# A transformer block on one core: weights laid out on the host, output halves packed for the projection, and part of each output's normalisation on GpSimd

## Chip, core and metric

One core of a Trainium2 chip runs the whole block. The time is device microseconds for one execution, the median of several runs; the profile shows one more execution. Four compute engines work beside each other, each in its own order, and wait for each other by semaphores: TensorE (PE; PEld is its weight load), VectorE (DVE), ScalarE (ACT) and GpSimd (POOL). SyncE (SP) issues most DMAs. TensorE's clock has two levels, 1.2 and 2.4 GHz; the profile gives the share of the upper one that was granted.

## The reference

For one sequence of 1024 tokens with 256 channels (cut to what matters; 16 heads of 16, of which 8 channels are "low"; 8 experts of width 128, the best two per token):

```python
xn = (x - mean(x)) / sqrt(var(x) + 1e-5)
fused = xn @ W_attn.T                       # Q_std, K_std, V, Q_low, K_low
ws, wr = sqrt(clip(w_std, 1e-8)), sqrt(clip(w_rec, 1e-8))        # one per head
Qf = concat(ws * Q_std, where(w_rec > 0.1, wr * K_low, ws * Q_low))
Kf = concat(ws * K_std, where(w_rec > 0.1, wr * Q_low, ws * K_low))
attn = softmax(causal(Qf @ Kf.T / 4)) @ V @ W_proj.T
probs = softmax((norm_w * xn * rsqrt(mean(xn * xn) + 1e-6)) @ router_w.T)
cw = the two largest of probs, divided by their sum, zero elsewhere
ffn = 4 * sum over e of cw[:, e] * ((silu(xn @ gate_w[e]) * (xn @ up_w[e])) @ down_w[e])
out = x + attn + ffn
```

## The kernel before, in words

Every float32 matrix product of the block but the value product is made of three: an operand is split into a high half in TensorE's short float32 format and a low half that holds the rest, and high x high, low x high and high x low are summed (`SPLIT3`). ScalarE usually makes the high half from PSUM, VectorE the low half by a subtraction; where both operands are in SBUF, GpSimd subtracts. Each engine's program is written out by hand in its order, and the semaphore counts fix what runs ahead of what.

*Preparation* (lines 294 to 776). SyncE loads the input in pairs of token tiles, then the attention weights, two pairs of experts and the output weights, 25 DMAs before it turns to the head stacks; ScalarE's queue loads the last input pair and the small tensors. VectorE measures, gathers and normalises the tokens (`measure`, `gather`, `deviations`, `norm`, lines 629 to 654), and from the middle on computes the heads' coefficients (`pick_coefs`, `weigh`). The list `PREP` (line 273) is the order of TensorE's units and of all who follow them: x (transposes of the input), wv and wqk (transposes of the value and the query and key weights, which lie row by row in DRAM), v (values, with the router's logits as eight more columns), qk (queries and keys), cw (transposes of the routing weights) and proj (transposes of the output weights). The query and key weights are first combined by coefficient, by ScalarE (line 551) and VectorE (`combine_weights`). The routing runs on VectorE between the qk units (`route_first` to `route_third`, lines 701 to 727). GpSimd clears the head stacks in between (lines 439 to 447) and then makes the first experts' low halves. SyncE waits for the stacks and the low halves of the queries (line 361), issues six stack loads of group 0 and then broadcasts the first routing weights (`spread_weight`, line 353).

*Mixture* (lines 837 to 850 for VectorE). Sixteen units of an expert by half of the tokens: gate and up products on TensorE, the activation on ScalarE and VectorE, GpSimd's weighing (line 462) and low half (line 467), the down product two units later. Between them run the score rows of group 0, of which VectorE takes maxima.

*Attention* (from line 858). Four groups of four heads; per group twelve units `ATTU`: four for the first half of the queries, eight for the second. In each unit TensorE computes four score blocks (line 1067), ScalarE exponentiates them (line 598), GpSimd zeroes what is not causal on diagonal units (`keep_causal`, line 472), and TensorE multiplies by the values one unit later (`values`, line 1070). Between the score blocks stand score rows for the maxima of the next group (`row_scores`, line 997), of which VectorE takes row maxima (`row_max`, line 802); three PSUM banks go round for them, so a late maximum holds TensorE. At the ninth unit the maxima are joined and turned (lines 817 to 834). At the end of a half, ScalarE copies the output with its row sums out of PSUM (line 587). Output m (0 to 7, two per group) is normalised two units later by VectorE in `normalise(m)`: transpose, reciprocal, multiplication, transpose back, high half (lines 869 to 887), with row maxima put between the steps; GpSimd makes the low half two units after that (`low_output`, line 480), but the last one is VectorE's (line 890).

*Projection* (`project`, line 1088). In the last group's units 8 to 11, TensorE multiplies the finished outputs by the output weights, three matmuls per token tile and group, 96 in all; the last group's second half comes behind the last value product. VectorE adds the result to the input and the mixture, and SyncE stores it.

## Time and profile before

| what | value |
|---|---|
| time, median of 3 runs | 272.15 us (272.06 to 275.17) |
| profiled execution: its time, its span | 276.67 us, 274.9 us |
| granted TensorE clock, mean | 0.969 |
| busy: TensorE, VectorE, ScalarE, GpSimd | 243.1, 184.6, 119.5, 114.9 us |
| chain that ended last, by engine | TensorE 50%, VectorE 24%, ScalarE 10% |
| DMA | 18,581 packets, 18.28 MB |

The span runs from the first to the last instruction; the execution's time holds 1.8 us around it. Busy time of an engine is an average over stages that have different limits. The chain is followed back from the last instruction, at each step to what released it. A matmul's end is modelled, and matmuls overlap in the pipeline, so a busy TensorE isn't one at its peak. In rows of a timeline, the bracket at the end gives the engine's idle time just before and who ended it.

### The profile page before, as it was taken

Reading aid. Unit: us, or ns where it says so; the run is one execution under the profiler, and the core shown is the slowest. Engines: PE = TensorE matmul, PEld = TensorE weight load, DVE = VectorE, ACT = ScalarE, POOL = GpSimd, SP = SyncE. Lnnn points to the kernel's source line nnn. Section 1 sums busy time; section 2 is a strip of 40 time slices with the busy share of each in tenths; the row PEclk is TensorE's granted clock in tenths of the full one; section 3 lists DMA queues with packets and bytes.
Section 4 is the critical chain, followed back from the end, with each engine's and each line's share of the span. In section 5 each row is a group of like instructions: output and inputs, shape, how many; then the busy total and the mean of one; then the engine's idle time right before and its main releaser. Section 6 shows DMA issues by size and latency. Waiting matters only on the chain.

```text
span 274.9 us, 4191 instructions
## 1 busy us (share of the span) xinstructions
PE 243.1 (88%) x1414; PEld 166.3 (60%) x1414; DVE 184.6 (67%) x542; ACT 119.5 (43%) x273; POOL 114.9 (42%) x148
## 2 busy tenths in 40 slices
PE   7569989999999997997799899998999899869944
PEld 2339867878788885886365555555545444466803
DVE  1998676478768767677689989999899903301032
ACT  1228644220230220100476666765757698705330
POOL 8146801857566676335723335350033504421000
PEclk9689999999999999999899999999999999979997
DMA  5577039979950211100394006900000000001002
GB/s 159 171 190 174 0 60 218 248 131 134 144 154 30 76 41 38 44 2 1 35 141 56 3 2 98 134 2 7 0 0 2 0 6 0 4 0 49 30 0 76
DMA packets 18581, 18.28 MB, mean 67 GB/s; under 512 B 6512, under 2 KB 15736, under 8 KB 17792
## 3 DMA queue, kind: packets, MB, share of 16 engines
q1 hardware_dynamic: 17680, 17.70, 31.5%
q10 hardware_dynamic: 880, 0.32, 0.5%
q8 instruction: 11, 0.18, 0.3%
q14 instruction: 10, 0.08, 0.1%
HBM read 10.51 MB, written 1.08 MB: 42 GB/s over the span
## 4 chain that ended last, share of the span: by engine, by line
PE 50%; DVE 24%; ACT 10%; issue 5%; POOL 4%; DMA 4%; SPq 2%; ACTq 0%
PE banks L997 10%; PE banks L1019 9%; PE banks L1083 8%; PE banks L1067 8%; ACT prob L598 6%; DVE banks L813 6%; PE banks L1098 6%; PE banks L1031 5%; DMA xs<-in_L_attn_x 2%; POOL act_t L462 2%; ACT oraw L587 2%; PE banks L969 2%; DVE mx L808 2%; DVE onrm L884 2%; DVE oturn L869 2%
## 5 line engine op out<-in xcount | busy, mean ns | idle before, releaser
L598 ACT ACTIVATE prob<-banks 128x512 f32<-128x512 f32 (+3 forms) x192 | 80.7, 500 | 55.0 <-PE banks L1067 54.3
L997 PE MATMUL banks<-k_stack,q_stack 128*128 128x512 f32 (+3 forms) x192 | 63.5, 364 | 4.2 <-DVE mx L813 2.1
L1067 PE MATMUL banks<-q_stack,k_stack 128*128 128x512 f32 (+3 forms) x192 | 62.5, 371 | 1.2 <-DVE xs L856 0.9
L813 DVE CUSTOM_DVE_ANT_0 banks<-banks,mask_w 128x128 f32<-128x128 f32 (+3 forms) x128 | 59.7, 513 | 2.6 <-PE banks L997 2.1
L477 POOL TENSOR_SCALAR_AFFINE_SELECT prob<-prob 128x256 f32<-128x256 f32 x64 | 26.5, 424 | 68.4 <-ACT prob L598 68.3
L1067 PEld LDWEIGHTS banks<-q_stack,k_stack 128*128 128x128 f32 x192 | 35.0, 191 | 30.1 <-ACT prob L598 18.5
L997 PEld LDWEIGHTS banks<-k_stack,q_stack 128*128 128x128 f32 x192 | 35.3, 189 | 16.1 <-DVE mx L813 6.5
L808 DVE TENSOR_REDUCE mx<-banks 128x1 f32<-128x512 f32 x64 | 41.2, 683 | 4.5 <-PE banks L997 4.3
L1083 PE MATMUL banks<-prob,v_aug 128*32 128x512 f32 (+3 forms) x384 | 41.8, 507 | 2.3 <-ACT prob L598 1.5
L467 POOL TENSOR_TENSOR act_lo<-act_t,act_hi 128x512 fp32r<-128x512 f32 x15 | 19.3, 1289 | 28.8 <-DVE act_hi L796 28.8
L580 ACT ACTIVATE act_t<-banks 128x512 f32<-128x512 f32 x16 | 9.6, 599 | 48.9 <-PE banks L1019 48.9
L462 POOL TENSOR_TENSOR act_t<-act_t,cwb 128x512 f32<-128x512 f32 x16 | 20.7, 1292 | 12.9 <-DMA cwb<-cw_scratch 12.9
L1019 PE MATMUL banks<-xnT_hi,gate_up_hi 128*128 128x512 f32 x64 | 25.8, 402 | 0.2
L1019 PE MATMUL banks<-xnT_lo,gate_up_hi 128*128 128x512 f32 x64 | 25.3, 395 | 0.0
L1019 PE MATMUL banks<-xnT_hi,gate_up_lo 128*128 128x512 f32 x64 | 25.2, 394 | 0.0
L782 DVE SCALAR_TENSOR_TENSOR act_t<-act_t,banks 128x512 f32<-128x512 f32 x16 | 11.0, 688 | 21.2 <-ACT act_t L580 21.2
L869 DVE STREAM_TRANSPOSE oturn<-oraw 128x512 f32<-128x512 f32 x8 | 5.7, 712 | 27.7 <-ACT oraw L587 27.7
L1031 PE MATMUL banks<-down_hi,act_hi 128*128 128x256 f32 x64 | 18.2, 284 | 0.6 <-DVE act_lo L799 0.6
L1031 PE MATMUL banks<-down_lo,act_hi 128*128 128x256 f32 x64 | 18.1, 283 | 0.0
L1031 PE MATMUL banks<-down_hi,act_lo 128*128 128x256 f32 x64 | 18.1, 282 | 0.0
L813 DVE DVE_READ_ACCUMULATOR2_ANT mx<- 128x1 f32 x128 | 17.9, 140 | 0.0
L1083 PEld LDWEIGHTS banks<-prob,v_aug 128*32 128x32 f32 x384 | 7.8, 108 | 14.3 <-ACT prob L598 6.8
(165 smaller groups left out, 361.2 us busy)
## 6 DMA issues: line engine op xcount, KB each, us to landing
cwb<-cw_scratch SPq DMA_DIRECT2D x16, 256.0 KB, 4.3
q_stack<-qT_hi SPq DMA_DIRECT2D x16, 128.0 KB, 4.6
k_stack<-kT_hi SPq DMA_DIRECT2D x16, 128.0 KB, 5.3
eraw<-in_L_ffn_gate_w SPq DMA_DIRECT2D x8, 128.0 KB, 3.9
eraw<-in_L_ffn_up_w SPq DMA_DIRECT2D x8, 128.0 KB, 4.1
eraw<-in_L_ffn_down_w SPq DMA_DIRECT2D x4, 256.0 KB, 6.0
xs<-in_L_attn_x SPq DMA_DIRECT2D x1, 1024.0 KB, 6.2
q_stack<-qT_lo SPq DMA_DIRECT2D x8, 128.0 KB, 5.1
```

The costliest lines, as they stand in the source:

```text
L462: pool.tensor_tensor(act_t[f % 3][:, :], act_t[f % 3][:, :], cwb[f % 3][:, :], ALU.mult).then_inc(act_w, 1)
L467: pool.tensor_tensor(act_s[f % 2][1][:, :], act_t[f % 3][:, :], act_s[f % 2][0][:, :], ALU.subtract).then_inc(act_lo, 1)
L477: pool.affine_select(out=part, in_=part, compare_op=ALU.is_ge, fill=0.0, base=0, pattern=[[0, 2], [1, P]], channel_multiplier=-1).then_inc ...
L598: nc.scalar.activation(prob[n % 3][:, hh, 0:w], STB[hh][:, wc - w:wc], ACT.Exp, scale=SCORE_SCALE).then_inc(p_done, 1)
L808: ins = nc.vector.tensor_reduce(mx[g % 2][:, piece, slot(heads[0]), qt:qt + 1], max_bank(g, i)[:, 0:w], AX, ALU.max)
L813: ins = nc.vector.tensor_tensor_reduce(src, src, mask_w[:, HALF - w:HALF], 1.0, MASKED, ALU.add, ALU.max, mx[g % 2][:, piece, slot(hh), qt ...
L997: ins = nc.tensor.matmul(max_bank(g, i)[:, j * wc:(j + 1) * wc], qst[g % 3][:, slot(hh), qt * P:(qt + 1) * P], kst[g % 3][:, hh // 2, k0:k ...
L1019: ins = nc.tensor.matmul(b[:, :], egu[e % 2][a][:, at + c * P:at + (c + 1) * P], xnT[z][:, c, hf * HALF:(hf + 1) * HALF], start=(c == 0 an ...
L1031: ins = nc.tensor.matmul(MIXB[tt // 2][:, (tt % 2) * C:(tt % 2 + 1) * C], act_s[f % 2][a][:, t * P:(t + 1) * P], edn[e % 3][z][:, :], star ...
L1067: nc.tensor.matmul(STB[hh][:, 0:wc], kst[g % 3][:, hh // 2, kt * P:(kt + 1) * P], qst[g % 3][:, slot(hh), q0 + w - wc:q0 + w], start=True, ...
L1083: ins = nc.tensor.matmul(PVB[hh * PAD:(hh + 1) * PAD, q0 - hf * HALF:HALF], vaug[:, kt, g * GH + hh, :], prob[n % 3][:, hh, 0:w], start=(k ...
L1098: ins = nc.tensor.matmul(OUTB[b][:, (tt % 2) * C:(tt % 2 + 1) * C], o_s[a][g][:, tt * P:(tt + 1) * P], projT[z][:, g, :], start=(g == 0 an ...
```

## The change

The host now reorders and transposes all weights and the input (`layouts`), so that each tensor is one DMA with long rows, and the transposes wv, wqk and proj leave `PREP`; the output is reordered on the host as well. The heads' coefficients come as one small tensor, broadcast over partitions, and are computed ahead of the second input pair. GpSimd multiplies the query, key and router weights by coefficients and makes all weights' low halves, ScalarE the high ones; the clearing of the second stacks moves behind the first experts. For the projection, an output's high and low halves lie side by side in the 32 rows of a head (`ohl`), the output weights are repeated for both, and the third product is made of weights that a factor (`top_half`) zeroes on the low rows; so there are two matmuls where there were three. For outputs 0 to 5, multiplication, copy of the high half and subtraction run on GpSimd three units after the half's end (`weigh_output`), VectorE transposes back one unit later (`turn_back`), and GpSimd places the result one after that (`place_output`). Outputs 6 and 7 stay with VectorE throughout.

```diff
-        PREP = [("x", c, 0) for c in range(CC)] + [("wv", c) for c in range(CC)] + [("x", c, 1) for c in range(CC)] \
-            + [("v", t) for t in range(TT - 2)] + [("wqk", c) for c in range(CC)] + [("v", t) for t in (TT - 2, TT - 1)] \
+        PREP = [("x", c, hf) for hf in range(2) for c in range(CC)] + [("v", t) for t in range(TT)] \
             + [("qk", b, hf) for b in (0, 1, 2) for hf in range(2)] + [("cw", hf) for hf in range(2)] \
-            + [("qk", 3, hf) for hf in range(2)] + [("proj", c) for c in range(CC)]
+            + [("qk", 3, hf) for hf in range(2)]
...
-        FIRST_SPLITS = (("wqk", 1), ("v", 7))
+        FIRST_SPLITS = (("v", 5), ("v", 7))
...
             def load_experts(i):
                 if i >= 2:
                     sp.wait_ge(ew_lo, 2 * (i - 1))
...
...
+                sp.dma_start(eraw[:, 2 * i % 4:2 * i % 4 + 2, :], w_exp[:, 2 * i:2 * i + 2, :]).then_inc(exp_in[i], 16)
...
             load_experts(0)
             load_experts(1)
-            sp.wait_ge(wpad_set, 1)
-            for c in range(CC):
-                sp.dma_start(wpad[:, c, :, 0:HD], w_proj[c * P:(c + 1) * P, :].rearrange("p (h d) -> p h d", h=H)).then_inc(wproj_in, 16)
...
+            pool.wait_ge(wvr_in, 16)
+            pool.wait_ge(few_in, 16)
+            pool.tensor_tensor(wvr_raw[:, :, C:C + E], wvr_raw[:, :, C:C + E],
+                               few[:, 2 * H:].unsqueeze(2).broadcast_to([P, CC, E]), ALU.mult).then_inc(wv_set, 1)
+            pool.wait_ge(wv_hi, 1)
+            pool.tensor_tensor(wT[1][:, :, 2 * C:], wvr_raw[:, :, :], wT[0][:, :, 2 * C:], ALU.subtract).then_inc(wv_lo, 1)
...
+            def spread_heads(v, n):
+                return v.unsqueeze(1).unsqueeze(3).broadcast_to([P, n, H, R])
...
+            pool.wait_ge(wqk_in, 16)
+            pool.wait_ge(scale_set, 3)
+            swapped = act_t[2][:, :].rearrange("p (c k h d) -> p c k h d", c=CC, k=2, h=H)
+            low_part = [wqk_raw[:, c, :].rearrange("p (k h r d) -> p k h r d", k=2, h=H, r=2)[:, :, :, 1, :] for c in range(CC)]
+            std_part = [wqk_raw[:, c, :].rearrange("p (k h r d) -> p k h r d", k=2, h=H, r=2)[:, :, :, 0, :] for c in range(CC)]
+            made = [act_t[c][:, :].rearrange("p (k h r d) -> p k h r d", k=2, h=H, r=2) for c in range(CC)]
+            for c in range(CC):
+                pool.tensor_tensor(made[c][:, :, :, 0, :], std_part[c], spread_heads(k_std, 2), ALU.mult)
+                pool.tensor_tensor(made[c][:, :, :, 1, :], low_part[c], spread_heads(k_low[:, :], 2), ALU.mult)
+                for kind in range(2):
+                    ins = pool.tensor_tensor(swapped[:, c, kind], low_part[c][:, 1 - kind],
+                                             k_swap[:, :].unsqueeze(2).broadcast_to([P, H, R]), ALU.mult)
+                ins.then_inc(weff_step, 1)
+                pool.wait_ge(weff_step, c + 1)
+                pool.tensor_tensor(made[c][:, :, :, 1, :], made[c][:, :, :, 1, :], swapped[:, c], ALU.add).then_inc(weff_done, 1)
+            for c in range(CC):
+                pool.wait_ge(wqk_hi, c + 1)
+                pool.tensor_tensor(wT[1][:, c, 0:2 * C], act_t[c][:, :], wT[0][:, c, 0:2 * C], ALU.subtract).then_inc(wqk_lo, 1)
             for k in range(4):
-                pool.wait_ge(prep_lo, lows(k) if k < 3 else lows(LAST_X))
                 ins = pool.memset(qst[0][:, k, :].bitcast(F32), 0.0)
             ins.then_inc(stack_set, 1)
-            for k in range(4):
-                pool.wait_ge(weff_done, k + 1)
-                pool.memset(qst[1][:, k, :].bitcast(F32), 0.0)
-            pool.wait_ge(prep_lo, lows(LAST_V))
-            ones_stack(1)
...
+            for k in range(4):
+                pool.memset(qst[1][:, k, :].bitcast(F32), 0.0)
+            ones_stack(1)
+            for c in range(2):
+                pool.wait_ge(pj_hi, c + 1)
+                part = slice(2 * c, 2 * c + 2)
+                pool.tensor_tensor(pj_raw[:, part, :], pj_raw[:, part, :], projT[0][:, part, :], ALU.subtract).then_inc(pj_rest, 1)
             for f, (e, hf) in enumerate(MIXU):
...
+            def weigh_output(m):
+                turned = oturn[:, :].rearrange("p (q d) -> p q d", d=PAD)
+                halves = ohl[:, :].rearrange("p (q d) -> p q d", d=PAD)
+                pool.wait_ge(o_step, 5 * m + 1)
+                pool.tensor_tensor(turned[:, :, 0:HD], turned[:, :, 0:HD],
+                                   osum[:, :].unsqueeze(2).broadcast_to([P, HALF // PAD, HD]),
+                                   ALU.mult).then_inc(o_step, 1)
+                pool.wait_ge(o_step, 5 * m + 2)
+                pool.tensor_copy(halves[:, :, 0:HD], turned[:, :, 0:HD]).then_inc(o_step, 1)
+                pool.wait_ge(o_step, 5 * m + 3)
+                pool.tensor_tensor(halves[:, :, HD:PAD], turned[:, :, 0:HD], halves[:, :, 0:HD],
+                                   ALU.subtract).then_inc(o_step, 1)
...
+            def place_output(m):
...
-                                   o_s[0][g][:, hf * HALF:(hf + 1) * HALF], ALU.subtract).then_inc(o_lo, 1)
+                pool.wait_ge(o_step, 5 * m + 5)
+                if m == 4:
+                    pool.wait_ge(stack_in[3], 16 * STACK_DMAS)
+                pool.tensor_copy(o_s[g][:, hf * HALF:(hf + 1) * HALF], onrm[m % 2][:, :]).then_inc(o_done, 1)
...
+                if n >= 3 and (n - 3) % NATT in HALF_ENDS and half_of(n - 3) < 2 * G - 2:
+                    weigh_output(half_of(n - 3))
+                if n >= 5 and (n - 5) % NATT in HALF_ENDS and half_of(n - 5) < 2 * G - 2:
+                    place_output(half_of(n - 5))
...
             act.wait_ge(clip_done, 1)
-            nc.scalar.activation(wroot[:, :, :], wclip[:, :, :], ACT.Sqrt).then_inc(wroot_done, 1)
+            nc.scalar.activation(wroot[:, :], wclip[:, :], ACT.Sqrt).then_inc(wroot_done, 1)
+            act.wait_ge(var_done, 1)
+            nc.scalar.activation(root[:, 0:4], veps[:, 0:4], ACT.Sqrt).then_inc(root_done, 1)
+            act.wait_ge(wv_set, 1)
+            nc.scalar.activation(wT[0][:, :, 2 * C:], wvr_raw[:, :, :], ACT.Copy).then_inc(wv_hi, 1)
+            act.wait_ge(var_done, 2)
+            nc.scalar.activation(root[:, 4:8], veps[:, 4:8], ACT.Sqrt).then_inc(root_done, 1)
...
-                                             scale=s2[:, k % 2:k % 2 + 1]).then_inc(weff_low, 1)
+                    for c in range(CC):
+                        act.wait_ge(weff_done, c + 1)
+                        nc.scalar.activation(wT[0][:, c, 0:2 * C], act_t[c][:, :], ACT.Copy).then_inc(wqk_hi, 1)
...
+                    c = u[2]
+                    act.wait_ge(wproj_in, 16)
+                    nc.scalar.activation(projT[0][:, 2 * c:2 * c + 2, :], pj_raw[:, 2 * c:2 * c + 2, :], ACT.Copy).then_inc(pj_hi, 1)
...
+                if f in (2, 3):
+                    part = slice(2 * f - 4, 2 * f - 2)
+                    act.wait_ge(pj_rest, f - 1)
+                    act.wait_ge(top_set, 1)
+                    nc.scalar.activation(projT[1][:, part, :], pj_raw[:, part, :], ACT.Copy,
+                                         scale=top_half[:, :]).then_inc(pj_lo, 1)
...
+            clip_coefs()
             measure(0)
+            dve.wait_ge(consts, 3)
+            nc.vector.tensor_reduce(top_half[:, :], identf[:, :].rearrange("p (h d) -> p h d", h=GH)[:, :, 0:HD],
+                                    mybir.AxisListType.XY, ALU.add).then_inc(top_set, 1)
+            weigh()
             chain(measure(1))
...
                 dve.wait_ge(o_out, m + 1)
                 nc.vector.transpose(oturn[:, :], oraw[b][:, :]).then_inc(o_turn, 1)
...
                 meanwhile()
-                dve.wait_ge(o_step, 3 * m + 1)
+                if m < 2 * G - 2:
+                    while maxima:
+                        meanwhile()
+                    return
...
                 nc.vector.tensor_tensor(turned[:, :, 0:HD], turned[:, :, 0:HD],
                                         osum[:, :].unsqueeze(2).broadcast_to([P, HALF // PAD, HD]),
                                         ALU.mult).then_inc(o_step, 1)
                 meanwhile()
-                dve.wait_ge(o_step, 3 * m + 2)
+                dve.wait_ge(o_step, 5 * m + 2)
+                nc.vector.tensor_copy(halves[:, :, 0:HD], turned[:, :, 0:HD]).then_inc(o_step, 1)
+                meanwhile()
+                dve.wait_ge(o_step, 5 * m + 3)
+                nc.vector.tensor_tensor(halves[:, :, HD:PAD], turned[:, :, 0:HD], halves[:, :, 0:HD],
+                                        ALU.subtract).then_inc(o_step, 1)
...
                 if m >= 2:
-                    dve.wait_ge(o_lo, m - 1)
-                if m == 4:
-                    dve.wait_ge(stack_in[3], 16 * STACK_DMAS)
-                nc.vector.transpose(onrm[b][:, :], oturn[:, :]).then_inc(o_step, 1)
-                meanwhile()
-                dve.wait_ge(o_step, 3 * m + 3)
-                nc.vector.tensor_copy(o_s[0][m // 2][:, cols], onrm[b][:, :]).then_inc(o_hi, 1)
-                if m == 2 * G - 1:
-                    dve.wait_ge(o_hi, m + 1)
-                    nc.vector.tensor_tensor(o_s[1][m // 2][:, cols], onrm[b][:, :], o_s[0][m // 2][:, cols],
-                                            ALU.subtract).then_inc(o_lo, 1)
+                    dve.wait_ge(o_done, m - 1)
+                nc.vector.transpose(onrm[b][:, :], ohl[:, :].bitcast(F32)).then_inc(o_step, 1)
+                if m >= 2 * G - 2:
+                    dve.wait_ge(o_step, 5 * m + 5)
+                    nc.vector.tensor_copy(o_s[m // 2][:, cols], onrm[b][:, :]).then_inc(o_done, 1)
...
+            def turn_back(m):
+                dve.wait_ge(o_step, 5 * m + 4)
+                if m >= 2:
+                    dve.wait_ge(o_done, m - 1)
+                nc.vector.transpose(onrm[m % 2][:, :], ohl[:, :].bitcast(F32)).then_inc(o_step, 1)
...
+                    if n >= 4 and (n - 4) % NATT in HALF_ENDS and half_of(n - 4) < 2 * G - 2:
+                        turn_back(half_of(n - 4))
...
             pe.wait_ge(warm_set, 1)
-            keep_warm(13)
+            keep_warm(20)
...
             def project(b, groups):
                 if groups[0] == 0:
+                    pe.wait_ge(pj_lo, 2)
                     pe.wait_ge(max_used, G * NMAX)
...
-                pe.wait_ge(o_lo, 2 * groups[-1] + b // 2 + 1)
+                pe.wait_ge(o_done, 2 * groups[-1] + b // 2 + 1)
...
                     for tt in (2 * b, 2 * b + 1):
-                        for n, (a, z) in enumerate(SPLIT3):
+                        for z in range(2):
                             ins = nc.tensor.matmul(OUTB[b][:, (tt % 2) * C:(tt % 2 + 1) * C],
-                                                   o_s[a][g][:, tt * P:(tt + 1) * P], projT[z][:, g, :],
-                                                   start=(g == 0 and n == 0 and tt % 2 == 0), stop=(g == G - 1 and n == 2),
+                                                   o_s[g][:, tt * P:(tt + 1) * P], projT[z][:, g, :],
+                                                   start=(g == 0 and z == 0 and tt % 2 == 0), stop=(g == G - 1 and z == 1),
```

## Rows read from the trace of the kernel before

**Rows 1.** Chain of waits in order of time, preparation: start us, us, engine, tile, line.

```profile
15.11 1.28 DVE xnT_lo L768 x2
...
19.88 4.67 PE banks L969 x36
...
27.29 1.64 PE banks L957 x6
...
37.06 0.61 DVE qT_lo L768
...
42.26 4.21 DMA cwb<-cw_scratch
```

**Rows 2.** Busy us by stretch: length, PE, PEld, DVE, ACT, POOL, clock, DMA share, GB/s.

```profile
167.50:187.20 19.70, 17.95 (x120) 9.90 (x120) 18.30 (x48) 13.12 (x34) 8.34 (x16) 1.00 0.59 82
...
220.00:241.00 21.00, 19.79 (x133) 8.88 (x132) 5.61 (x12) 17.94 (x46) 6.76 (x14) 1.00 0.01 3
...
243.10:247.60 4.50, 4.50 (x25) 4.50 (x26) 0.00 (x0) 0.00 (x0) 0.00 (x0) 0.62 0.00 0
247.60:261.90 14.30, 14.30 (x105) 10.20 (x105) 1.37 (x2) 6.77 (x14) 0.81 (x2) 1.00 0.11 38
```

**Rows 3.** TensorE's timeline: three matmuls and the idle time ahead of each.

```profile
171.91 0.50 PE L997 MATMUL banks<-k_stack,q_stack 128*128 128x256 f32 x2 [0.49 <-DVE mx L808]
...
187.23 0.28 PE L1005 MATMUL banks<-identf,mx 128*32 128x128 f32 x1 [0.82 <-DVE mx L821]
...
243.07 0.36 PE L1098 MATMUL banks<-projT_hi,xnT_hi 128*128 128x256 f32 x1 [2.11 <-POOL kT_lo L484]
```

**Rows 4.** Chain of waits in order of time, from 243 us on: the projection.

```profile
243.07 4.56 PE banks L1098 x24
...
249.37 3.07 PE banks L1098 x24
...
268.66 2.94 PE banks L1098 x12
```

**Rows 5.** VectorE's timeline, preparation.

```profile
6.79 0.75 DVE L633 BATCH_NORM_STATS2 stats<-xs 128x6 f32<-128x256 f32 x2 [1.76 <-DMA xs<-in_L_attn_x]
...
9.40 0.16 DVE L627 SCALAR_TENSOR_TENSOR rstd<-root,quot 128x4 f32<-128x4 f32 x1
...
16.56 1.16 DVE L765 CAST wT_hi<-rwf 128x8 fp32r<-128x8 f32 x1
...
30.43 0.66 DVE L704 TENSOR_TENSOR lg<-lg,top 128x64 f32<-128x64 f32 x1
...
32.09 0.96 DVE L708 TENSOR_TENSOR hot<-pri,top 128x64 f32<-128x64 f32 x1
...
33.69 0.21 DVE L713 SCALAR_TENSOR_TENSOR lg<-hot,lg 128x64 f32<-128x64 f32 x1
```

**Rows 6.** GpSimd's timeline, preparation.

```profile
15.85 1.84 POOL L441 MEMSET q_stack<- 128x1024 f32 x2 [7.01 <-DVE xnT_lo L768]
...
29.71 1.30 POOL L452 TENSOR_TENSOR gate_up_lo<-eraw,gate_up_hi 128x512 fp32r<-128x512 f32 x1
30.98 0.73 POOL L453 TENSOR_TENSOR down_lo<-eraw,down_hi 128x256 fp32r<-128x256 f32 x1
```

**Rows 7.** Groups of instructions by line: two of GpSimd.

```profile
L477 POOL TENSOR_SCALAR_AFFINE_SELECT prob<-prob 128x256 f32<-128x256 f32 x64 | 26.5, 424 | 68.4 <-ACT prob L598 68.3
...
L433 POOL TENSOR_TENSOR wpick<-wrow,hot 128x16 f32<-128x16 f32 x4 | 0.8, 221 | 1.1 <-DMA wrow<-in_L_attn_w_rec 1.1
```

**Rows 8.** VectorE's timeline around the normalisation of an output.

```profile
179.54 0.42 DVE L875 TENSOR_TENSOR oturn<-oturn,osum 128x256 f32<-128x256 f32 x1
...
180.75 0.43 DVE L887 CAST xnT_hi<-onrm 128x512 fp32r<-128x512 f32 x1
...
184.26 0.70 DVE L813 CUSTOM_DVE_ANT_0 banks<-banks,mask_w 128x512 f32<-128x512 f32 x1 [0.21 <-PE banks L997]
```

**Rows 9.** GpSimd's timeline, group 3: the causal mask of the fourth unit, second half.

```profile
233.81 0.41 POOL L477 TENSOR_SCALAR_AFFINE_SELECT prob<-prob 128x256 f32<-128x256 f32 x1 [0.36 <-ACT prob L598]
```

More of the change, by code:

```diff
@@ L163, with block_kernel @@
 MAX_BANK = max_banks()
[L166 removed]
+def block_kernel(nc, x, small, w_qk, w_vr, w_pj, w_exp, out):
     with ExitStack() as ctx:
@@ L216, in block_kernel @@
             act_t = [eb(f"act_t{b}", [P, HALF]) for b in range(3)]
-            weff = [act_t[k // 2][:, (k % 2) * C:(k % 2 + 1) * C] for k in range(4)]
             act_s = [[eb(f"act_{n}{b}", [P, HALF], F32R) for n in ("hi", "lo")] for b in range(2)]
@@ L1137 @@
     arrays, args = {}, []
-    for name in _INS:
-        a = np.ascontiguousarray(inputs[name])
+    for name, a in layouts(*(np.asarray(inputs[n]) for n in _INS)).items():
+        a = np.ascontiguousarray(a)
         arrays[f"in_{name}"] = a
         args.append(nc.dram_tensor(f"in_{name}", a.shape, mybir.dt.from_np(a.dtype), kind="ExternalInput").ap())
-    out = nc.dram_tensor("out_y", [1, T, C], F32, kind="ExternalOutput")
+    out = nc.dram_tensor("out_y", [P, TT, C], F32, kind="ExternalOutput")
     block_kernel(nc, *args, out.ap())
     r = run_bass_kernel_spmd(nc, [arrays], core_ids=[0])
-    return r.results[0]["out_y"]
+    return r.results[0]["out_y"].transpose(1, 0, 2).reshape(1, T, C)
```

205 lines of the change are left out of this document (66 added, 139 removed).

## The prediction

> **What bounds the kernel now.** I read the page's slices first, then the chain of waits in order of time, then the busy time of each stretch, and last the timelines of single engines where the chain changes hands. Three stretches matter, each with its own limit.
>
> The preparation (0 to 46 us). From 15 us the chain goes [rows 1]: the low halves of the transposed input on VectorE (15.11, two of them, to 16.39), a stretch in which VectorE works on the turned value weights, the value matmuls (19.88), the first query matmuls (27.29), the routing on VectorE up to the last query low half (37.06 to 37.67), then SyncE's queue, which issues six stack loads before the first weight broadcast (42.26), whose landing at 46.47 lets GpSimd weigh the first expert's activations. TensorE is at the experts a little earlier, but needs that GpSimd work soon, so this chain, not TensorE's own, dates the mixture.
>
> Head groups 0 to 2 (130 to 220 us). TensorE looks full, but in the second group's 19.7 us from 167.5 on VectorE is busy 18.30 [rows 2], and TensorE is held by it: 0.49 us at 171.91 and 0.82 at 187.23 as shown, more in truth since a matmul's modelled tail overlaps the gap [rows 3]. From each group's second unit to the turn of its successor's maxima, VectorE sets the pace.
>
> The last group and the projection (220 to 275 us). From 220 to 241 ScalarE is busy 17.94 of 21.0 [rows 2]. Then TensorE idles 2.11 us until 243.07 for GpSimd's low half of output 6 [rows 3], and the projection runs: 24, 24, 18, 18 and at the very end 12 matmuls [rows 4] (the two of 18 are left out there). After that wait the granted clock is 0.62 for 4.5 us, the average of both levels; from 247.6 it is 1.00 [rows 2]. A projection matmul takes 3.07/24 = 0.13 us at the upper level, 4.56/24 = 0.19 in the first block, 2.94/12 = 0.245 in the last, which is again near the lower level.
>
> **The change, part by part.** All terms are against the profiled execution, 276.67 us (its span of 274.9 and 1.8 around it); the median of the runs is 272.15, 4.5 lower, and I carry the difference over to it unchanged.
>
> *Last group and projection.* Packing the high and low half of an output side by side makes 64 projection matmuls out of 96. Output 6 is finished on VectorE with no GpSimd step, and by the durations of its steps now that ends at about 240.9, when TensorE is ready: the wait of 2.1 us goes. Without it I see no reason for the clock to drop, so the first block is 16 x 0.13 = 2.05 instead of 4.56: -2.5. The second is 16 x 0.13: -1.0. The third and fourth have 12 of 18 each, so 6 x 0.13 less, twice: -1.55. The last is 8 of 12 at the low level: -1.0. VectorE's last chain before it swaps a 512-wide subtraction for a copy and a subtraction of 256: nothing. TensorE stays the limit here, as ScalarE is busy only 6.77 of 14.3 [rows 2]. Against it: GpSimd's three new steps for output 5 stand in its queue ahead of the causal mask of the fourth unit, whose second half (233.81 to 234.22) [rows 9] now releases that unit's value product. Three steps of together 2.0 us (below) delay that mask by 1.2, of which ScalarE's running exponentials hide two thirds: +0.4. Sum: -2.1 - 2.5 - 1.0 - 1.55 - 1.0 + 0.4 = -7.8. If the clock falls all the same and GpSimd delays more, -6.5; with no delay, -8.2.
>
> *Head groups 0 to 2.* Of every output VectorE loses the multiplication (0.42) and the cast (0.43) [rows 8], 0.85; the transpose back is only moved two units later and stays between the same turns. Six outputs are concerned, but the sixth falls into group 3, where VectorE has time: 5 x 0.85 = 4.25 is the upper end. It is not had in full: where VectorE runs ahead it meets TensorE, as at 184.26, where it waited 0.21 already [rows 8]; I take off 0.25 per output for that. And the moved transpose waits for GpSimd. Its prices: a two-input operation of 256 elements takes 0.73 [rows 6]; the copy is not in the trace, and its nearest row is the one-input selection of 256 elements, 0.42 [rows 7], its upper end the two-input 0.73. So 0.73 + 0.42 + 0.73 and two hand-overs are about 2.0 us, begun behind the unit's masks; for the even outputs this ends just when VectorE wants to transpose, and I take 0.1 per output. That leaves 5 x (0.85 - 0.35) = 2.5. Lower end: 0, or +0.5 if GpSimd's copy costs 0.73 and every transpose waits for it. The Trainium skill, "GPSIMD Engine Reference", section 4.1, Engine selection, calls one-input operations there roughly line-rate; by that the copy would be an estimated 0.25 us and the sum 0.5 us better at most.
>
> *Preparation.* Removed: the turned value weights with their long casts on VectorE, from 16.39 to 19.88 [rows 1], -3.5; and the eight transposes of the query weights. These show in 27.29 - 19.88 = 7.4 us against 48 value matmuls at 0.125 (36 take 4.67, with a tail of some 0.2): 6.0, so -1.4. The projection's transposes on TensorE go too, at no gain, as the chain doesn't pass there. The new loads (8 issues on SyncE ahead of the stacks instead of 25) bring the input no later; I count nothing, as VectorE's coefficient work now stands between the first two input pairs and ends at about 7.0, 0.2 after the second pair's start now (6.79) [rows 5]: +0.2.
>
> Added: GpSimd now multiplies and splits weights, twelve operations of 0.4 to 1.3 us from about 9 to 17 us, beside VectorE's normalisation. What that does, the trace shows. An 8-element cast took 1.16 us at 16.56 and ended at 17.72 [rows 5], right behind two GpSimd memsets (15.85 to 17.69) [rows 6]. The routing's two-input operation at 30.43 took 0.66 and ended at 31.09, right behind GpSimd's subtraction (29.71 to 31.01), while one like it at 33.69, with GpSimd idle, took 0.21. VectorE and GpSimd exclude each other there, for whole instructions. The normalisation has three two-input operations of 0.16 (9.40 is the third) [rows 5] per half of the tokens. In the first half I expect two of them to be caught, one behind the value weights' split (1.3) and one behind a 256-element product (0.73): +1.9. In the second half three behind shorter operations: +0.8. So the value matmuls start 3.5 - 0.2 - 2.7 = 0.6 earlier, and the query matmuls 2.0. Then the routing: three operations are caught now, the first by 0.45, the last (32.09) by 0.74, together 1.6 [rows 5]; two still are, behind the experts' split, by 1.2: -0.4. Last, the clearing of the second stacks (0.92 per 1,024 columns [rows 6], six of them) has moved behind two experts' splits, and its end, 35.6 us by adding up GpSimd's operations, is 0.3 later than the query low halves, for which alone SyncE waits now: +0.3. Sum: -2.0 - 0.4 + 0.3 = -2.1.
>
> The Trainium skill, "SBUF — State Buffer", section "SBUF: two separate sides", has this as an exclusive lock: VectorE with two SBUF inputs or in a two-port mode against a GpSimd operation. It would leave the row maxima, which read PSUM, alone. Were they caught too, at some 0.4 us for each of the three new operations of five outputs, the groups would lose 6 us.
>
> Bounds: if the lock catches nothing, -4.9 (then the second stacks' clearing, at about 32.8, is late next). Above, GpSimd's strided, broadcast operands are not in the trace at this size; the nearest row, a broadcast product of 16 elements in eight short runs, takes 0.22 [rows 7], so I take the plain prices. At half as much again ScalarE would wait for the weights ahead of the value copies, and the part would come to +1.
>
> **The sum:** -7.8 - 2.5 - 2.1 = -12.4; 276.67 becomes 264.3, and the median 272.15 becomes 259.8.
>
> **Rivals.**
> A. The preparation gives nothing: lock and slower GpSimd together make it +0.7 instead of -2.1. For it: each of some eight two-input operations can be caught. Against: GpSimd has gaps while it waits for ScalarE. Time: 262.6, at worst 267.
> B. Both hardly bite: -4.9, the groups -4.0, the end -8.2. For it: with ScalarE's copy 0.6 later the first half passes free. Time: 255.0.
> C. The groups give nothing, since TensorE, 91% busy there, is the limit and the moved transpose waits for GpSimd. For it: the 0.21 at 184.26; against: 18.30 of 19.7. Time: 262.3.
> D. Slower. GpSimd pays for every short run. The outputs' steps walk 16 runs each (6 x 3 x 16 = 288), the weights' products about 256, and each stands in GpSimd's queue on a path. Price p per run: 544p, equal to the gain at p = 0.023 us; at 0.05 the time is 272.15 - 12.4 + 27.2 = 287. Against: eight runs in the 16-element product would then cost 0.18 of its 0.22, while the slope from 512 to 256 elements (1.30 to 0.73) puts 16 elements at 0.2 with no run cost at all.
>
> **How the numbers follow.** The forecast, 257 to 262.2, has 0.43; A 0.22 (0.05 of it above 266.7); B 0.18; C 0.12; D 0.05 (0.02 of it within 2% of now). 2%, 5.4 us, is about what a measurement of this kernel can tell from no change, so faster means under 266.7. Faster: 0.43 + 0.17 + 0.18 + 0.12 = 0.90; within: 0.05 + 0.02 = 0.07; slower 0.03. The range, 254.5 to 266.0, reaches B and C whole and most of A, and leaves out D and the rest of A.
>
> **What would show it.** Right: TensorE's first projection block directly behind a value product, 16 matmuls at 0.13; no GpSimd releaser before it. VectorE's normalisation operations in the first 18 us stretched to 0.5 to 1.2 us with GpSimd's ends at theirs; value matmuls at about 19.3, the first broadcast at about 40. VectorE's idle time before the moved transposes under 0.3 us each. Wrong: GpSimd operations of 256 strided elements well over 0.8 us; the value product of groups 0 to 2 waiting for a mask; a wait of TensorE ahead of the projection; a granted clock below 1.00 in its first block.

## The result, and the profile after

The changed kernel takes 263.25 us (median of 4 runs, 261.82 to 266.08) beside 272.88 us of the kernel before on the same chip: 9.6 us between the medians. The ratio is 0.9584 (95% interval 0.9516 to 0.9652), by which the gain would be 11 us; it leaves out the one run of the change in a slower state (266.08). Its profiled execution took 264.40 us (span 262.4), 264.3 was forecast; the median lies inside the range of 254.5 to 266.0, 3.45 us above the forecast of 259.8 and above the 262.2 up to which the prediction counted it as its forecast. The profile agrees with the sum better than the reasons deserve, as the experiments show: luck has a part in it.

The page of the changed kernel, the granted clock in 40 slices and the DMA line:

```profile
PEclk9959999999999999999979999999999999999995
...
DMA packets 6837, 18.55 MB, mean 71 GB/s; under 512 B 1688, under 2 KB 1944, under 8 KB 5920
```

The host layouts cut 18,581 packets to 6,837. The clock has three dips: in the preparation, at the start of the head groups, and at the end.

Busy time of the changed kernel by stretch, columns as in [rows 2]; the borders are the first add behind the mixture, the joins of the maxima of groups 1 to 3, the projection's first matmul, and the end of the last add:

```profile
127.27:151.86 24.59, 21.65 (x131) 12.37 (x131) 20.45 (x55) 14.53 (x37) 13.72 (x22) 0.93 0.47 65
151.86:183.13 31.27, 30.19 (x193) 17.44 (x193) 28.02 (x90) 20.95 (x50) 14.32 (x25) 1.00 0.38 52
...
214.39:235.72 21.33, 19.52 (x133) 8.91 (x133) 5.68 (x13) 18.00 (x46) 7.38 (x17) 1.00 0.01 3
235.72:259.44 23.72, 18.19 (x124) 11.97 (x120) 6.00 (x11) 9.20 (x18) 1.28 (x4) 0.93 0.06 23
```

In a head group VectorE is now busy 28.0 of 31.3 us and TensorE 30.2.

The chain of waits of the changed kernel in order of time, preparation and projection:

```profile
9.59 3.21 DVE xs L655 x4
...
20.37 2.55 POOL wT_lo L430 x2
22.91 3.58 POOL q_stack L432 x4
...
33.98 1.76 POOL k_stack L382
...
40.18 4.32 DMA cwb<-cw_scratch
...
227.46 0.60 POOL oturn L478
...
235.79 2.11 PE banks L1085 x16
...
256.64 2.09 PE banks L1085 x8
```

Set against [rows 1], VectorE's turned weights are gone and GpSimd stands on the chain from 20.37 to 35.74. The broadcast starts at 40.18 instead of 42.26. The blocks of [rows 4] are now 16 matmuls in 2.11 and 8 in 2.09, and nothing waits ahead of the first.

VectorE's timeline of the changed kernel, preparation and one transposition back:

```profile
9.39 0.16 DVE L629 SCALAR_TENSOR_TENSOR rstd<-root,quot 128x4 f32<-128x4 f32 x1
9.59 3.21 DVE L655 TENSOR_SCALAR xs<-xs,mv,rstd 128x256 f32<-128x256 f32 x4
12.71 0.74 DVE L635 BATCH_NORM_STATS2 stats<-xs 128x6 f32<-128x256 f32 x2
...
15.80 1.86 DVE L655 TENSOR_SCALAR xs<-xs,mv,rstd 128x256 f32<-128x256 f32 x4
...
29.82 0.67 DVE L700 SCALAR_TENSOR_TENSOR pri<-lg,rank 128x64 f32<-128x64 f32 x1
...
30.78 0.22 DVE L702 TENSOR_TENSOR hot<-pri,top 128x64 f32<-128x64 f32 x1
...
148.53 0.71 DVE L895 STREAM_TRANSPOSE onrm<-ohl 128x512 f32<-128x512 f32 x1
```

GpSimd's timeline of the changed kernel: beside that normalisation, and its three steps on one output:

```profile
9.67 1.29 POOL L406 TENSOR_TENSOR wT_lo<-wvr_raw,wT_hi 128x528 fp32r<-128x528 f32 x1 [0.75 <-ACT wT_hi L530]
10.92 0.67 POOL L420 TENSOR_TENSOR act_t<-wqk_raw,wroot 128x256 f32<-128x256 f32 x1
...
146.59 0.62 POOL L478 TENSOR_TENSOR oturn<-oturn,osum 128x256 f32<-128x256 f32 x1
147.28 0.40 POOL L482 CAST ohl<-oturn 128x256 fp32r<-128x256 f32 x1
147.75 0.74 POOL L484 TENSOR_TENSOR ohl<-oturn,ohl 128x256 fp32r<-128x256 f32 x1
```

The three steps take 0.62, 0.40 and 0.74, and VectorE's transposition at 148.53 has no idle time before it. Strided halves cost GpSimd nothing extra: rival D is out. The copy's 0.40 is near the 0.42 of the row that the prediction took, and not the 0.25 that it estimated beside it; a copy of 512 elements (line 493) takes 0.61, so that 256 more elements cost 0.21 and some 0.2 is there whatever the size. The row maxima stayed free of GpSimd: each of the 64 plain ones of 512 columns took 0.65 to 0.69 in both kernels. What did not go as told is 9.59: the first half's two-operand operations ran free at 0.16, and the normalisation, which has one tensor operand and two scalars per row, took 3.21 for four.

The rest of this document goes by stage lengths. They are read from the timelines of SyncE (first broadcast), VectorE (first add behind the mixture, joins, end of the last add) and TensorE (projection); us:

| profiled execution | broadcast at | to first add | group 0 | group 1 | group 2 | to projection | to last add |
|---|---|---|---|---|---|---|---|
| before | 42.26 | 87.08 | 25.02 | 32.64 | 32.62 | 23.45 | 29.24 |
| before_again | 40.47 | 86.99 | 23.71 | 32.63 | 32.59 | 23.44 | 27.78 |
| after | 40.18 | 87.09 | 24.59 | 31.27 | 31.26 | 21.33 | 23.72 |
| after_again | 39.86 | 86.91 | 24.76 | 31.30 | 31.28 | 21.35 | 23.72 |
| all_on_vector | 39.25 | 88.39 | 24.67 | 34.38 | 34.65 | 20.97 | 23.71 |
| output5_on_vector | 40.00 | 88.05 | 23.18 | 31.30 | 31.29 | 20.97 | 23.72 |
| three_edits | 39.59 | 87.82 | 24.42 | 31.11 | 31.10 | 20.16 | 22.99 |

### The profile page after: what moved, and what is told of

It reads as the page before. It is cut to its first block, busy times and chain, and to the rows that moved or that the text cites. A ratio compares the mean times of both kernels' runs of the same rounds, so it can differ in the third digit from the quotient of the medians.

```text
span 262.4 us, 4067 instructions
## 1 busy us (share of the span) xinstructions
PE 236.8 (90%) x1369; PEld 159.6 (61%) x1369; DVE 176.8 (67%) x511; ACT 118.7 (45%) x268; POOL 128.5 (49%) x173
## 4 chain that ended last, share of the span: by engine, by line
PE 46%; DVE 22%; POOL 13%; ACT 8%; issue 5%; DMA 3%; SPq 2%; ACTq 0%; DVEq 0%
PE banks L1069 10%; PE banks L1005 10%; PE banks L983 9%; PE banks L1053 8%; DVE banks L800 6%; ACT prob L608 6%; PE banks L1017 5%; DVE mx L795 4%; PE banks L1085 4%; POOL act_t L455 2%; DMA cwb<-cw_scratch 2%; SPq L311 2%; DVE xs L655 2%; DMA few<-in_small 1%; POOL gate_up_lo L438 1%
## 5 line engine op out<-in xcount | busy, mean ns | idle before, releaser
L608 ACT ACTIVATE prob<-banks 128x512 f32<-128x512 f32 (+3 forms) x192 | 79.5, 497 | 44.6 <-PE banks L1053 44.4
L983 PE MATMUL banks<-k_stack,q_stack 128*128 128x512 f32 (+3 forms) x192 | 62.8, 361 | 2.4 <-DVE mx L800 0.9
L470 POOL TENSOR_SCALAR_AFFINE_SELECT prob<-prob 128x256 f32<-128x256 f32 x64 | 25.2, 407 | 55.6 <-ACT prob L608 55.3
L460 POOL TENSOR_TENSOR act_lo<-act_t,act_hi 128x512 fp32r<-128x512 f32 x15 | 19.3, 1288 | 28.8 <-DVE act_hi L783 28.8
```

Source lines behind the costliest of these rows:

```text
L460: pool.tensor_tensor(act_s[f % 2][1][:, :], act_t[f % 3][:, :], act_s[f % 2][0][:, :], ALU.subtract).then_inc(act_lo, 1)
L470: pool.affine_select(out=part, in_=part, compare_op=ALU.is_ge, fill=0.0, base=0, pattern=[[0, 2], [1, P]], channel_multiplier=-1).then_inc ...
L608: nc.scalar.activation(prob[n % 3][:, hh, 0:w], STB[hh][:, wc - w:wc], ACT.Exp, scale=SCORE_SCALE).then_inc(p_done, 1)
L983: ins = nc.tensor.matmul(max_bank(g, i)[:, j * wc:(j + 1) * wc], qst[g % 3][:, slot(hh), qt * P:(qt + 1) * P], kst[g % 3][:, hh // 2, k0:k ...
```

## Experiments

**Both kernels once more (before_again, after_again).** No edit; each unchanged kernel got a second profile.

> The kernel before, unchanged, profiled once more, to see what of the preparation's 2.1 us is chance. Theory (two roundings of 8 columns, 1.16 and 0.87 us beside GpSimd's clearing in the first profiled execution, were caught by chance; in the kernel with output 6's low half on VectorE the same two took 0.27 and 0.21): they fall out differently again, and the first broadcast starts anywhere from 40.4 to 42.3. Rival (they are caught every time): 1.0 to 1.2 and 0.9 again, broadcast at 42.0 to 42.4.

> The changed kernel, unchanged, profiled once more. Theory (its preparation is set by waits that return in every execution, and the difference between executions lies in whether TensorE's clock falls in the mixture or at the first head group's start): first broadcast at 39.6 to 40.5; from the first add of the mixture to the first group's join 23.2 us where the first value product beside it takes 1.06, 24.6 where it takes 1.9. Rival (the first broadcast moves as in the kernel before): outside 39.6 to 40.5.

They took 271.92 and 264.04 us. VectorE's timeline of the kernel before, second profile:

```profile
16.36 0.27 DVE L765 CAST wT_hi<-rwf 128x8 fp32r<-128x8 f32 x1
...
17.33 0.21 DVE L765 CAST wT_hi<-rwf 128x8 fp32r<-128x8 f32 x1
```

In the first profile the cast of 16.56 took 1.16 [rows 5], and the next, by the same timeline, 0.87. That the broadcast starts 1.79 us earlier here comes mostly from these two casts (1.55). TensorE's stall ahead of the projection is there again, and the busy time of the stretch behind it (columns as in [rows 2]) is another than before:

```profile
239.83 0.36 PE L1098 MATMUL banks<-projT_hi,xnT_hi 128*128 128x256 f32 x1 [2.11 <-POOL kT_lo L484]
```

```profile
239.83:244.20 4.37, 4.37 (x36) 3.68 (x36) 0.69 (x1) 0.93 (x2) 0.00 (x0) 1.00 0.00 0
```

The same wait of 2.11 us, and the clock stays at 1.00 where [rows 2] have 0.62 for 4.5 us. So the held casts and the half-rate block come and go between executions of the same kernel; before_low6_vector, whose preparation is the same, has the broadcast at 40.47 too. The change's own broadcast moves less: 39.86 here, 39.25 to 40.53 in the seven kernels below whose preparation is the change's, a little beyond the 39.6 to 40.5 expected. In after_again the first half's two-operand operations were caught as well (1.29 and 0.55 instead of 0.16) and the normalisation took 2.30. It is the commoner case: of the nine profiles with this preparation, five have one of those operations at 1.17 to 1.29; in the other four all ran free and the normalisation took 2.96 to 3.21.

**Output 6's low half on VectorE in the kernel before (before_low6_vector).**

```
-                if m == 2 * G - 1:
+                if m >= 2 * G - 2:
                     dve.wait_ge(o_hi, m + 1)
```

The subtraction follows there; GpSimd's low_output leaves output 6 out.

> The kernel before with the low half of output 6 made by VectorE (0.69 us behind its copy) instead of GpSimd behind the masks; nothing else changed. Theory (the stall ahead of the projection comes from this low half alone, and the half-rate matmuls of the first block come from the stall): the low half ends at 240.3, TensorE goes from the value product at 240.9 straight into the projection, no wait of 2.11; the first block's 24 matmuls take 3.1 instead of 4.56: profiled 276.7 - 3.6 = 273.1. Rival (the clock falls in that block anyway): only the wait goes, 276.7 - 2.1 = 274.6.

272.44 us, ratio 0.9897 (0.9849 to 0.9945). TensorE's timeline:

```profile
240.25 0.64 PE L1083 MATMUL banks<-prob,v_aug 128*32 128x256 f32 x8 [0.59 <-POOL prob L477]
240.82 0.39 PE L1098 MATMUL banks<-projT_hi,xnT_hi 128*128 128x256 f32 x1
```

The stall goes as expected; a mask is late next by 0.59, so that the stretch to the projection shrinks by 1.74 (23.45 to 21.71), not 2.1. By the times VectorE makes it late: two of GpSimd's masks take 0.61 and 0.85 us instead of 0.41, beside VectorE's cast at 238.60 and the subtraction added here, 239.06 to 239.83. The block took 2.97 up to the next score block, but before_again had 2.95 with the stall in place: the half of the theory that ties the clock to this wait falls. The gain in time is within 2% of no change.

**All outputs on VectorE (all_on_vector).** The change's packed form without its GpSimd steps:

```
-                if m < 2 * G - 2:
+                if m < 0:
```

The bounds in GpSimd's loop, at turn_back and at VectorE's copy change likewise, and VectorE takes over GpSimd's wait ahead of output 4.

> The changed kernel with every output's weighting, rounding, rest and copy on VectorE, nothing of them on GpSimd. Theory (VectorE's work sets the pace of the head groups once it is loaded): against the changed kernel each of five outputs brings VectorE 0.43 + 0.29 + 0.43 + 0.46 = 1.6 us more; its busy time in the second and third group's stretch goes from 28.0 to 31.2 us, and the stretch from 31.3 to about 34.2 (the 31.2 and the 2.9 that it stood idle there before the change); the three groups together take about 7.5 us longer, the mask delay of 0.46 at output 5 goes: profiled time 264.4 + 7.0 = 271.4. Rival (TensorE sets the pace, VectorE's work falls into its idle 3.3 us a group): a group grows by 0.7 at most, 264.4 + 1.5 = 266.

270.19 us, ratio 0.9847 (0.9784 to 0.9909); profiled 270.66. Busy time of group 1, and then TensorE's timeline in groups 0 and 1:

```profile
152.31:186.69 34.38, 30.73 (x193) 17.31 (x193) 31.16 (x98) 21.46 (x50) 10.26 (x17) 1.00 0.34 48
```

```profile
147.07 0.50 PE L985 MATMUL banks<-k_stack,q_stack 128*128 128x512 f32 x1 [1.39 <-DVE mx L800]
...
181.47 0.50 PE L985 MATMUL banks<-k_stack,q_stack 128*128 128x512 f32 x1 [1.40 <-DVE mx L800]
```

34.4 against 34.2 foretold, and TensorE waits 1.4 for a maximum: VectorE sets the pace. Packing alone makes the groups longer than before (34.4 against 32.6), since an output then has two more operations on VectorE (0.29 + 0.43): its busy time in group 1 goes from 29.65 (before_again) to 31.16. The move to GpSimd is what turns that round: 3.1 and 3.4 us in groups 1 and 2, and 1.5 in group 0 against output5_on_vector, where the clock is at 1.00 too: 8.0.

**GpSimd's weight products held back (products_after_norm, products_after_all_norms).**

```
             pool.wait_ge(wv_hi, 1)
+            pool.wait_ge(xn_done, 4)
```

The second kernel waits for 8.

> The changed kernel with GpSimd's value rest and query and key products held back until VectorE has normalised the first four input tiles. Theory (VectorE and GpSimd hold each other up while both read two operands, or a scalar per row): the first half's four normalisations take 1.4 us instead of 3.2, the second half's stay at about 1.9; first transposes 1.8 earlier, and GpSimd, whose products end near 17.4, is still waiting for ScalarE then, so that the first broadcast lands at 38.4 instead of 40.2: 264.4 - 1.8 = 262.6. Rival 1 (the normalisations are slow for another reason, such as the transfers that land beside them): still 3.2 us, no gain. Rival 2 (GpSimd's shifted products date the stacks): normalisations 1.4, broadcast still at 40.2, 264.4.

> The changed kernel with GpSimd's value rest and products held back until all eight input tiles are normalised. Theory (the two engines hold each other up): both halves' normalisations take 1.4 us for four, the small operations ahead of them 0.16 to 0.19 each, the second half is normalised by about 14.0 instead of 17.6, and the value matmuls start near 17.5 instead of 19.76. But GpSimd's chain now sets the end: rest and products 14 to 20.4, second rest of the query and key weights to about 22.9 (after: 22.9), stacks cleared at about 35.8, so the first broadcast stays at 40.2 or a little later. Rival (VectorE and TensorE set the end): broadcast near 38.2.

VectorE's timeline of products_after_norm, and of products_after_all_norms:

```profile
9.59 1.38 DVE L656 TENSOR_SCALAR xs<-xs,mv,rstd 128x256 f32<-128x256 f32 x4
...
14.00 2.52 DVE L656 TENSOR_SCALAR xs<-xs,mv,rstd 128x256 f32<-128x256 f32 x4
```

```profile
9.59 1.38 DVE L656 TENSOR_SCALAR xs<-xs,mv,rstd 128x256 f32<-128x256 f32 x4
...
13.33 1.38 DVE L656 TENSOR_SCALAR xs<-xs,mv,rstd 128x256 f32<-128x256 f32 x4
```

With GpSimd idle four normalisations take 1.38, beside its products 1.67 (busy_tail) to 3.21: the hold-up is shown. The Trainium skill, "SBUF — State Buffer", section "SBUF: two separate sides", puts under its exclusive lock not only VectorE operations with two SBUF inputs but also those in a two-port mode; the traces agree for these normalisations, while the statistics beside the same products stayed at 0.74. It is worth little: in the first kernel the second half is caught the more (2.52 instead of 1.86) and the broadcast starts at 39.25, 0.93 earlier, half of what was expected; all_on_vector has 39.25 too with the preparation as it was, so that even this much is not told from chance. In the second the value matmuls start at 17.52, but GpSimd clears the stacks until 36.91 and the broadcast comes at 40.81. The times, 264.26 (ratio 0.9614, 0.9546 to 0.9683) and 264.89 (one run), show no gain; in the first, a dip of the clock to 0.83 from 100 to 110 us took the 0.93 back. By the second, GpSimd's chain has little room behind VectorE's; it is one profile.

**What holds the head groups now (late_turn_back, turn_behind_scores, turn_back_in_gap).** VectorE's transposition back one unit later and behind the join; TensorE's turn of the maxima behind the next unit's scores; for even outputs the transposition at the end of the group, GpSimd's copy a unit behind each; the three edits in this order:

```
-   if n >= 4 and (n - 4) % NATT in HALF_ENDS and ...: turn_back(half_of(n - 4))
    if turns(g, i): join_max(g + 1); split_max(g + 1)
+   if n >= 5 and (n - 5) % NATT in HALF_ENDS and ...: turn_back(half_of(n - 5))
```
```
+   behind = i > 0 and turns(g, i - 1)
    for hh in range(GH):
        scores(g, i, hh)
-       if todo: row_scores(*todo.pop(0))
+       if todo and not behind: row_scores(*todo.pop(0))
+   if behind: turn_max(g + 1)
```
```
-   if n >= 4 and (n - 4) % NATT in HALF_ENDS and ...: turn_back(half_of(n - 4))
+   for m in range(2 * G - 2):
+       if n == m // 2 * NATT + HALF_ENDS[m % 2] + (4 if m % 2 else 8): turn_back(m)
```

> The changed kernel with VectorE's second transpose of outputs 0 to 5 one unit later and behind the join of the maxima, and GpSimd's copy one unit later. Theory (the 0.71 us transpose stands on the path to the turn, for which TensorE idles 0.87): the turn comes 0.65 us earlier in each of three groups, the idle ahead of it falls to about 0.2: 264.4 - 1.9 = 262.5. Rival (the group's length is TensorE's 30.2 us of work and the turn's wait only moves): 264.4 within 0.3.

> The changed kernel with TensorE's turn of the maxima put behind the next unit's four scores. Theory (in the head groups TensorE's order is the limit now, and its only idle time there is the 0.87 us ahead of the turn): the scores fill that time in three groups, 264.4 - 2.6 = 261.8, and the joins come 30.4 us apart instead of 31.3. Rival (VectorE's or ScalarE's work is the limit, TensorE's idle time moves elsewhere): joins still 31.2 apart, 264.4 within 0.4.

> The changed kernel with VectorE's second transpose of the even outputs three units later than late_turn_back had it less one (four units later than in the change), where VectorE stands idle, and GpSimd's copy a unit behind it. Theory (around each turn VectorE works without a gap for some 12 us and sets the pace there; the transpose only moved within that stretch in late_turn_back): it leaves the stretch, each join comes 0.65 us earlier, joins 30.6 apart instead of 31.3, 264.4 - 1.9 = 262.5. Rival (TensorE's 30.2 us and its wait ahead of the turn set the pace): joins 31.2 to 31.3 apart, 264.4 within 0.4.

Ratios 0.9564 (0.9495 to 0.9633), 0.956 (0.9491 to 0.963) and 0.9575 (0.9491 to 0.9658), none apart from the change's own; groups 1 and 2 took 31.15 and 31.43, 31.35 and 31.37, 31.00 and 31.00, instead of 31.27 and 31.26. The first two theories fall. VectorE's timeline of turn_behind_scores has the joins:

```profile
150.34 0.18 DVE L808 TENSOR_TENSOR mx<-mx 128x16 f32<-128x16 f32 x1
...
181.69 0.17 DVE L808 TENSOR_TENSOR mx<-mx 128x16 f32<-128x16 f32 x1
```

TensorE's idle time ahead of the turn falls from 0.87 to 0.29 there and the joins stay 31.35 apart: only the last stretch, where VectorE has no maxima left, got shorter, 21.33 to 20.51. Taking the transposition out of VectorE's gapless stretch gave 0.27 of 0.65, and 0.16 in three_edits below: at most a part of that theory holds. Which of the two engines holds each part of the remaining 31 us stays open.

**The end (output5_on_vector, busy_tail).**

```
-   if m < 2 * G - 2:
+   if m < 2 * G - 3:
```
```
    values(G - 1, NATT - 1)
+   for _ in range(16): nc.tensor.matmul(STB[0], kst[(G - 1) % 3][:, 0, 0:P], qst[(G - 1) % 3][:, 0, 0:HALF], ...)
```

The first diff is output5_on_vector's (all bounds of that kind change), the second busy_tail's.

> The changed kernel with output 5 (whose turn falls into the last head group, where VectorE has no maxima left) normalised on VectorE as outputs 6 and 7 are. Theory (GpSimd's three steps stand ahead of the masks of a later unit there, 0.83 us of TensorE's wait): the wait ahead of that value product goes, -0.46 (what the last group lost in the changed kernel against the kernel before): 263.9. Rival (the masks are late for another reason): 264.4.

> The changed kernel with 16 more matmuls (the last unit's scores again, into a bank that nobody reads any more) behind the last value product, where TensorE waits for output 7. Theory (the last projection matmuls go at the 1.2 GHz level because TensorE stood idle ahead of them): these 16 end near 256.1, the granted clock stays at 1.00, the last eight matmuls take 0.13 each instead of 0.26, the last add ends at about 258.7 instead of 259.4: 264.4 - 0.7 = 263.7. Rival (the clock is low there whatever TensorE does): last eight still 2.1 us, 264.4 or, where the added matmuls end late, more.

263.65 us (ratio 0.9591, 0.9484 to 0.9698) and 262.35 (0.9567, 0.9482 to 0.9651). The stretch to the projection goes from 21.33 to 20.97 with output 5 on VectorE, 0.36 where 0.46 was expected. TensorE's timeline of busy_tail:

```profile
249.93 3.96 PE L1111 MATMUL banks<-q_stack,k_stack 128*128 128x512 f32 x16
254.28 0.39 PE L1085 MATMUL banks<-projT_hi,kT_hi 128*128 128x256 f32 x1 [0.39 <-DVE kT_hi L886]
...
255.21 0.28 PE L1085 MATMUL banks<-projT_lo,kT_hi 128*128 128x256 f32 x1
```

The last eight begin 0.12 apart and not 0.21 as in the twelve profiles without these 16, and the projection stretch takes 22.96 instead of 23.72. Here, behind 4 us of idle time, the low clock does come from the idle time: with 16 matmuls in it the clock stays up.

**Together (three_edits):** turn_behind_scores, output5_on_vector and busy_tail, and turn_back_in_gap beside them.

> The changed kernel with busy_tail, turn_behind_scores, output5_on_vector and the later transpose of turn_back_in_gap together. From their own stretches: turn_behind_scores -0.8 between the last join and the projection, output5_on_vector -0.4 there, busy_tail -0.7 between the projection's start and the last add: projection about 20.1 us after the last join (21.3 in the change) and the last add's end 23.0 after that (23.7). With no gain in the groups 264.4 - 1.9 = 262.5, with the theory of turn_back_in_gap 260.6, where the clock falls as often as in the profiled execution of the change. Rival (the last stretch is set by ScalarE's exponentials, so that the two edits there do not add up): -0.8 there alone, 262.9.

261.95 us (6 runs, 261.01 to 262.84), ratio 0.9552 (0.9501 to 0.9603). Busy time by stretch:

```profile
214.04:234.20 20.16, 19.20 (x133) 8.52 (x131) 7.92 (x18) 17.74 (x46) 5.68 (x14) 1.00 0.01 3
234.20:257.19 22.99, 21.20 (x140) 14.12 (x136) 5.92 (x11) 9.20 (x18) 1.27 (x4) 1.00 0.06 24
```

The two stretches come out as expected, 20.16 and 22.99, 1.9 us less together; the head groups hardly differ (31.11 and 31.10). The interval overlaps the change's own, so that a gain over it is seen in the stretches and not in the runs.

## Why the prediction was right, and where it was wrong

*Last group and projection, -7.8.* In the two profiles first compared: -2.12 to the projection's start, -5.52 to the last add, and +0.37 behind it, where an output transfer takes 2.5 us from issue to landing instead of 2.2: -7.3. The stall, the saved matmuls and the delayed mask (+0.4; 0.36 measured with output 5 on VectorE) hold, though stall and mask together told -1.7 to the projection's start; for the other 0.4 no run shows a cause. What failed is the clock's share of the first block: "without it I see no reason for the clock to drop" made the half rate a part of the stall. before_again has the stall without the half rate, and against it the projection stretch gains 4.06, not 5.52.

*Head groups, -2.5.* Measured -3.2: with the clock at 1.00 on both sides (before_again, output5_on_vector) -0.5, -1.3 and -1.3. The mechanism held and the size was off: 0.25 per output for VectorE's meeting TensorE and 0.1 for its wait on GpSimd were taken off the 0.85; five times 0.64 came, so that 0.2 of the 0.35 was lost. Rival C, groups give nothing, is out.

*Preparation, -2.1.* Measured -2.08, and for the most part not for the reasons given. The -3.5 removed was read off one execution in which two casts were held 1.55 us longer than in before_again; against that one the broadcast gains 0.3 (after) or 0.6 (after_again), between the forecast of 2.1 and rival A, whose preparation gives nothing. No run turns the layouts alone back. The lock was foreseen, and its victims in part: for the first half +1.9 was put on two-operand operations, and in this execution +1.8 fell on the normalisations, of which nothing was told; in the five profiles counted above both were held. Two of three routing operations were caught, the stacks were cleared at 35.74, the value matmuls started at 19.76, where two, 35.6 and 19.3 were told.

*The median.* The failed step is carrying the difference of 4.5 us between profile and median over unchanged; after the change it was 1.15 (264.40 and 263.25). The profiled execution of before held 3.2 us that a second one did not (1.8 in the preparation, 1.4 in the first block); a median that does not hold them cannot lose them. With before_again as the base the terms are -0.6, -3.2, -2.1, -4.1 and +0.3, together -9.7, from 271.92 to 262.2, which is where the change's runs of 261.82 and 262.11 lie; its two profiled executions, 264.40 and 264.04, hold the dip of 1.4 us told of at the end. That compares executions with few dips on either side: on three other chips the kernel before had medians of 275.0 to 275.1 (7 to 13 runs). By the runs alone the size stays open, since the forecast's own ratio, 259.8 to 272.15 or 0.955, lies inside the interval measured.

## What to carry to other kernels

A stretched instruction that the change is to remove should be looked for in a second execution before it becomes a term: both the held casts and the half-rate block were gone there, worth 3.2 of the 12.4 us forecast. When work moves to GpSimd, list not only VectorE's two-operand operations beside it but the one-operand ones that were held here too, scalings by row and casts in SBUF; the statistics ran free. A form that saves TensorE work (64 matmuls for 96) may cost the engine that paces another stage more than it saves: all_on_vector against before_again loses 4.8 us in the head groups and saves 4.1 in the projection stretch. With the stall gone (2.5 to the projection's start) it still gained 1.8 over these stages; the move to GpSimd gave the 8.0 on top.

## What was not expected of the hardware

The first value product of group 0 goes at half rate in some executions (1.93 us in the change) and at full rate in others (1.06): in 9 and 5 of the 14 profiles of this case; the two profiles of the kernel before have one of each. Busy time of group 0 in output5_on_vector, against 24.59 at a clock of 0.93 in the change:

```profile
128.05:151.23 23.18, 20.22 (x131) 11.81 (x131) 20.33 (x54) 14.47 (x37) 13.77 (x22) 1.00 0.50 69
```

That is 1.4 us for one dip, with the same 1.0 us of idle time ahead of the product in both; in turn_back_in_gap, where the group's clock is 0.87, it took 25.62. Four profiles (all_on_vector, output5_on_vector, products_after_norm and three_edits) have another dip in the mixture, 0.83 from 100 to 110 us, and take 87.8 to 88.4 from the broadcast to the first add, where the others take 86.6 to 87.1. A wait of 2.11 us ahead of the projection was followed by a dip in one profile and by none in the other, the wait of some 4 us at the end by a dip every time. What decides in between, no run here tells.

GpSimd's clearings, which read nothing, held VectorE's small casts up as its products do: 1.16 us for a cast begun at 16.56 beside two clearings from 15.85 to 17.69 [rows 5, 6], and 0.27 for one begun at 16.36 beside three from 15.65. A subtraction of two SBUF operands at 16.66, in the midst of these three, took 0.17. The Trainium skill, "SBUF — State Buffer", section "SBUF: two separate sides", says that the one which starts first keeps the port pair for its whole instruction; by that, whether a cast slips in between two clearings is a matter of a few hundred nanoseconds, and these two rows agree.
